# Local attention in a one-core transformer kernel: heads scored in pairs on 64 rows, probabilities at absolute key positions, one value projection per tile

## The chip, the cores and the metric

One core of a Trainium2 chip runs the whole kernel. The time is the device time of one execution in microseconds (us); the result is compared by the median of several runs. Engines: TensorE (PE for matmuls, PEld for its weight loads), VectorE (DVE), ScalarE (ACT), GpSimd (POOL), SyncE (SP, which here only issues DMAs). Each takes its own instructions in the order in which they are written; they meet by semaphores.

## The reference

The kernel computes eight sublayers on 32 sequences of 256 rows with 128 channels, each one normed and added to the rows. The change touches the attention inside one of them, L2's feed-forward slot, which is a small transformer of two layers, so that it occurs twice (depth 0 and 1):

```python
h = shift_token(x)                      # half of the channels come from the row before
q, k, v = split(h @ wqkv, 3)            # 8 heads of 64
q, k = l2norm(q) * qs, l2norm(k) * ksc
q, k = rotary_xpos(q, k)
o = local_attention(q, k, v)            # window 64: 0 <= i - j <= 64, scores scaled by 8
x = x + o @ wo
```

A row attends to itself and to the 64 rows before it. With 128 query rows in a tile, tile 0 needs keys 0 to 127 and tile 1 needs keys 64 to 255.

## The kernel before, in words

All rows stay in SBUF between stages. A stage is one block of instructions for all engines; the two stages `l2t0` and `l2t1` come from one function, `local_attn_stage`. It works through 16 turns of two sequences ("lanes"), each of two tiles of 128 rows. A *unit* is a lane, a tile and a group of four heads, so a turn has 8 units and a lane's half of it has 4. I name these by their order: A (tile 0, heads 0 to 3), B (tile 0, heads 4 to 7), C (tile 1, heads 0 to 3), D (tile 1, heads 4 to 7).

The order is written out by hand and is a software pipeline. In a unit's step TensorE first scores the *next* unit (L2412, mask added by bf16 matmuls at L2417), then waits for the exponential of its own unit, transposes its probabilities (L2526), weighs the values of the *former* unit (L2474), and then does preparing work for the sequence of the other lane: in A the q, k and v projections of tile 0 (L2436, L2441), the transposes of q and k of this lane's tile 1 (L2450) and the output projection y of an earlier tile (L2497); in B the projections of tile 1 and the transposes of o (L2489); in C the q/k transposes of the other lane's tile 0, the transposes of the next rows (L2458) and a y; in D transposes of o. All these transposes and y share two PSUM banks `pT`, taken in turn: a bank is filled when ScalarE has copied it out (semaphore `passed_copied`). Projections share the two banks of `pQ`.

ScalarE does in its own written order: the exponential (L2618), the copies of transposed probabilities (L2626), in A and B a copy and a square of q and of k (L2573, L2574) and the copies of v (L2578), then the copies of q and k transposed (L2587, L2588, L2590), of rows (L2596, L2597), of o (L2607) and y (L2611). VectorE takes the highest score and subtracts it (L2312, L2313), computes norms and the rotary products (L2265 to L2275), divides the outputs (L2293, L2294) and adds y to the rows (L2301). GpSimd raises norms to the power -1/2 (L2369) and adds the two rotary products (L2371), 1024 columns wide.

What the change touches, as it is before:

- *Scores.* A head has 64 channels, and two heads lie above each other in the 128 partitions of `kT`. The stationary `qT` has two copies, one with the upper heads zeroed and one with the lower, so that a product over all 128 partitions gives one head. The scores bank is written in two halves, `par` 0 and 1; each half has its own wait and its own signal, and VectorE treats it alone.
- *Probabilities* of tile 1 stand at columns 0 to 191, which are keys 64 to 255.
- *Values.* They are kept by blocks that tile 1 needs: keys 0 to 127, keys 64 to 127 again (on partitions 0 to 63), and keys 128 to 255. So tile 0 has four projections, q, k, v and the 64 rows once more, and tile 1 has three.

Of the kernel before, what the change touches and what calls it, by code (L numbers as in the profile page):

```python
# [11 lines left out]
P = 128  # L12
# [2084 lines left out]
def local_attn_stage(nc, core, W, depth):  # L2097
# [10 lines left out]
    with ExitStack() as ctx:  # L2108
# [33 lines left out]
        pS = S.ps("pS", [P, 2, 2, 256])  # L2142
# [4 lines left out]
        FILLS = 7  # L2147
        (weights_in, zeroed, tables_ready, fill_in_psum, fill_copied, n2_ready, inv_ready, parts_ready, sum_ready, qk_ready,
         passed_in_psum, passed_copied, scores_in_psum, below_ready, prob_ready, o_in_psum, o_ready,
         y_added) = (S.sem(s) for s in (  # L2150
             "weights_in", "zeroed", "tables_ready", "fill_in_psum", "fill_copied", "n2_ready", "inv_ready", "parts_ready",
# [3 lines left out]
        def blocks(t):  # L2155

            return [(0, 128, 0)] if t == 0 else [(64, 192, 2), (0, 64, 1)]
# [60 lines left out]
        with nc.Block() as block:  # L2218
# [14 lines left out]
            def _(eng):  # L2233
# [27 lines left out]
                def parts(i, lane, t):  # L2261
# [6 lines left out]
                    for a in range(2):  # L2268
                        q4 = raw[t][:, a, :].rearrange("p (h s d) -> p h s d", h=H, s=2)
                        r4 = rotated[t][:, a, :].rearrange("p (h s d) -> p h s d", h=H, s=2)  # L2270
                        for s in range(2):
                            eng.tensor_tensor(r4[:, :, s, :], q4[:, :, 1 - s, :],
                                              sin_f[:, t, a, s * HALF:(s + 1) * HALF].unsqueeze(1).to_broadcast([P, H, HALF]),
                                              ALU.mult)
                        ins = eng.tensor_tensor(direct[t][:, a, :].rearrange("p (h d) -> p h d", h=H),  # L2275
                                                raw[t][:, a, :].rearrange("p (h d) -> p h d", h=H),
                                                cos_f[:, t, a, :].unsqueeze(1).to_broadcast([P, H, D]), ALU.mult)
# [27 lines left out]
                def turn(i, more, last):  # L2305
                    outputs, add_y = finish(i, more, i)
                    for u, (n, t, g) in enumerate(units):
                        K = 128 + 64 * t
                        for par in range(2):
                            eng.wait_ge(scores_in_psum, i * (2 * U) + (2 * u + par + 1))  # L2310
                            two = slice(2 * par, 2 * par + 2)
                            chain.link(eng.tensor_reduce(highest[u % 2][:, two], pS[:, par, :, 0:K], AX.X, ALU.max))  # L2312
                            eng.tensor_tensor(prob[u % 2][:, two, 0:K], pS[:, par, :, 0:K],  # L2313
                                              highest[u % 2][:, two].unsqueeze(2).to_broadcast([P, 2, K]),
                                              ALU.subtract).then_inc(below_ready, 1)
# [41 lines left out]
            def _(eng):  # L2357
                chain = Chain(eng, S.p_chain)
                for n in range(2):
                    eng.memset(qT[n][:, :, :, :], 0.0).then_inc(zeroed, 1)  # L2360
                eng.wait_ge(zeroed, 2)

# [32 lines left out]
            def _(eng):  # L2395
                eng.wait_ge(weights_in, 128)

                def scores(i, u, qk_passed=None):
# [4 lines left out]
                    lo = 64 * t  # L2403
                    K = 128 + 64 * t
# [669 lines left out]
```

## Time and profile before

| | |
|---|---|
| time, median of 3 runs | 10016.84 us (10004.32 to 10019.08) |
| profiled execution, its own time | 10024.14 us |
| its span, first to last instruction | 10022.6 us |
| mean granted matrix clock | 0.920 of full speed |
| PE busy | 8334.8 us, 83% |
| VectorE busy | 6792.8 us, 68% |
| ScalarE busy | 5868.8 us, 59% |
| GpSimd busy | 1379.8 us, 14% |
| local-attention stages | 6369.7 to 7386.4 and 7627.2 to 8642.6 us |

How to read it: busy time is the union of an engine's records, and matmul records overlap, since each one is shown until its result has landed; how fast matmuls follow each other is read from their starts. An f32 matmul leaves two records, a bf16 one leaves one. In a timeline row, neighbouring records of one line are merged (x8 is eight records), and the bracket tells how long the engine stood idle before the row and what released it.

### The profile page before, as it was taken

What the parts mean: (1) busy time and instruction counts of PE and PEld (TensorE: products, weight loads), DVE (VectorE), ACT (ScalarE), POOL (GpSimd) and SP (SyncE); (2) the same over time, 40 slices, a digit from 0 to 9 for tenths busy, and PEclk for the clock granted to TensorE, in tenths of its full rate; (3) what the DMA queues carried; (4) which work ended last, traced back from release to release, by engine and by line L of the source; (5) the groups of instructions that cost most, each with busy time, mean ns of one, the idle gap of its engine ahead of it and who ended that gap; (6) DMA issues with size and microseconds to landing.
All of it is one profiled execution on the core that took longest, in us unless ns stands there. A gap on an engine that the chain in (4) does not pass through costs nothing. (4 is left out here: it accounts for less than half of the span.)

```text
span 10022.6 us, 156584 instructions
## 1 busy us (share of the span) xinstructions
PE 8334.8 (83%) x54698; PEld 5932.9 (59%) x54714; DVE 6792.8 (68%) x13940; ACT 5868.8 (59%) x10215; POOL 1379.8 (14%) x1293
## 2 busy tenths in 40 slices
PE   6887778998887888888799985688888888779985
PEld 5666665776663444444567763466665666547664
DVE  7999997775448999988622225677755666557763
ACT  6777776775337777777444432455544555337773
POOL 0000000001210000000011111334412333110001
PEclk8888888999998888888899996899999999889997
DMA  0000000000001122221200000000000000000000
GB/s 29 0 0 0 0 0 4 0 0 9 0 4 46 69 77 77 78 77 69 77 0 0 0 2 0 7 0 0 0 3 7 0 0 0 3 7 0 0 3 17
DMA packets 54618, 167.17 MB, mean 17 GB/s; under 512 B 8074, under 2 KB 31200, under 8 KB 37728
## 3 DMA queue, kind: packets, MB, share of 16 engines
q1 hardware_dynamic: 54496, 165.56, 4.6%
q8 instruction: 74, 1.21, 0.0%
q14 instruction: 48, 0.39, 0.0%
HBM read 157.13 MB, written 8.42 MB: 17 GB/s over the span
## 5 line engine op out<-in xcount | busy, mean ns | idle before, releaser
L1920 ACT ACTIVATE l1a_bond<-l1a_bond,l1a_pos 128x512 f32<-128x512 f32 x1024 | 655.6, 715 | 262.7 <-DVE l1a_bond L1661 260.2
L820 ACT ACTIVATE l1f_hT<-l1f_pH,l1f_b 128x512 f32<-128x512 f32 x512 | 352.1, 688 | 521.7 <-PE l1f_pH L768 512.9
L1661 DVE TENSOR_TENSOR l1a_bond<-l1a_a_bond,l1a_b_bond_in 128x2048 f32<-128x2048 f32 x256 | 585.9, 2288 | 33.1 <-DVE l1a_prod L1617 18.2
L395 DVE TENSOR_TENSOR_SCAN l0a_state<-l0a_decay,l0a_drive 128x1024 f32<-128x1024 f32 x256 | 584.3, 2283 | 34.2 <-ACT l0a_decay L581 34.2
L1665 DVE TENSOR_TENSOR l1a_dmg<-l1a_a_dmg,l1a_b_dmg 128x2048 f32<-128x2048 f32 x256 | 585.2, 2286 | 0.0
L1739 PEld LDWEIGHTS l1a_p<-l1a_prod,ident 128*128 128x128 f32 x4096 | 485.4, 198 | 152.5 <-issue 80.0
L494 PE MATMUL l0a_pY<-l0a_prod,ident 128*128 128x256 f32 x2048 | 563.5, 425 | 1.1 <-DVE l0a_prod L400 1.1
L2369 POOL TENSOR_TENSOR l2t_inv<-l2t_n,minus_half 128x16 f32<-128x16 f32 x128 | 386.0, 3016 | 1209.0 <-DVE l2t_n L2267 1208.8
L1739 PE MATMUL l1a_p<-l1a_prod,ident 128*128 128x128 f32 x4096 | 504.5, 283 | 55.1 <-DVE l1a_prod L1617 46.1
L776 PEld LDWEIGHTS l1f_pY<-l1f_w,l1f_hT 128*128 128x128 f32 x4096 | 496.0, 200 | 75.4 <-issue 38.3
L575 ACT ACTIVATE l0a_dta<-l0a_dt,l0a_floor,l0a_a_neg 128x255 f32<-128x255 f32 x1024 | 529.8, 594 | 3.6 <-DVEq L352 3.6
L776 PE MATMUL l1f_pY<-l1f_w,l1f_hT 128*128 128x128 f32 x4096 | 500.7, 284 | 33.7 <-DVE l1f_r L708 33.7
L1829 PE MATMUL l1a_pBond<-l1a_bond,l1a_w_bond 128*32 128x512 f32 x2048 | 309.4, 679 | 231.3 <-ACT l1a_bond L1920 225.7
L1924 ACT ACTIVATE l1a_dmg<-l1a_dmg 128x2048 f32<-128x2048 f32 x256 | 487.0, 1902 | 0.0
L494 PEld LDWEIGHTS l0a_pY<-l0a_prod,ident 128*128 128x128 f32 x2048 | 425.4, 219 | 64.6 <-DVE l0a_prod L400 1.5
L768 PE MATMUL l1f_pH<-l1f_xT,l1f_w 128*128 128x512 f32 x1024 | 460.9, 595 | 0.0
L708 DVE SCALAR_TENSOR_TENSOR l1f_r<-l1f_pY,l1f_gates,l1f_r 128x128 f32<-128x128 f32 x512 | 144.3, 345 | 428.7 <-PE l1f_pY L776 426.4
L2474 PE MATMUL l2t_pO<-l2t_v,l2t_probT 128*128 128x65 f32 (+1 forms) x3072 | 395.9, 275 | 0.0
L1328 ACT ACTIVATE l0t_prob<-l0t_pS,l0t_floor 128x128 f32<-128x128 f32 (+1 forms) x1024 | 347.3, 422 | 78.2 <-DVE l0t_floor L1040 78.1
L1328 ACT ACTIVATE l3a_prob<-l3a_pS,l3a_floor 128x128 f32<-128x128 f32 (+1 forms) x1024 | 347.3, 422 | 68.7 <-DVE l3a_floor L1040 68.2
L2474 PEld LDWEIGHTS l2t_pO<-l2t_v,l2t_probT 128*128 128x128 f32 (+1 forms) x3072 | 379.0, 193 | 9.0
L2412 PE MATMUL l2t_pS<-l2t_kT,l2t_qT 128*128 128x128 f32 (+1 forms) x2048 | 376.1, 310 | 3.6 <-ACT l2t_kT L2590 2.9
(474 smaller groups left out, 20362.8 us busy)
## 6 DMA issues: line engine op xcount, KB each, us to landing
l1a_window<-val_rows SPq DMA_DIRECT2D x128, 1024.0 KB, 4.6
val_rows<-l1a_val SPq DMA_DIRECT2D x32, 128.0 KB, 1.9
out<-rows SPq DMA_DIRECT2D x1, 4096.0 KB, 15.9
l1f_w<-L_ffn_W SPq DMA_DIRECT2D x1, 2048.0 KB
l2t_wqkv<-L_ffn_wqkv SPq DMA_DIRECT2D x2, 768.0 KB, 4.2
l0a_w_conv<-L_attn_conv_w SPq DMA_DIRECT2D x1, 1024.0 KB, 4.9
l0a_pick<-bc_pick SPq DMA_DIRECT2D x1, 1024.0 KB, 6.9
l0f_w<-L_ffn_w SPq DMA_DIRECT2D x1, 1024.0 KB, 6.8
```

The source lines that it names most:

```text
L395: chain.link(eng.tensor_tensor_scan(out=state[k][:, :, :].rearrange("p g s -> p (g s)"), data0=decay[k][:, :, :].rearrange("p g s -> p (g ...
L494: ins = eng.matmul(pY[:, half, :], core.ident[:, :], prod[w % 2][:, g, :], start=(s == 0), stop=(s == STATES - 1))
L575: ins = eng.activation(dta[k][:, g, 1:SEQ], dt[n][:, half, 1:SEQ], ACT.Relu, bias=floor[:, 0:1], scale=a_neg[:, half, first + g:first + g ...
L768: eng.matmul(pH[k % 4][:, :], w1[:, e, c * P:(c + 1) * P], S.xT[0][:, :], start=True, stop=True).then_inc(h_in_psum, 1)
L776: ins = eng.matmul(pY[e % 2][:, t * P:(t + 1) * P], hT[e % 2][:, c, t * P:(t + 1) * P], w2[:, e * FC + c, :], start=(c == 0), stop=(c == F ...
L1328: ins = eng.activation(prob[u % 2][:, r, lo:hi], pS[:, r, lo:hi], ACT.Exp, bias=floor[u % 2][:, a, r:r + 1], scale=scale)
L1661: eng.tensor_tensor(bond[b % RING][:, :, :, :], windows_of(a_bond, b), b_bond_in[:, half, :, :].unsqueeze(1).to_broadcast([P, BATCH, SEQS, ...
L1665: eng.tensor_tensor(dmg[b % RING][:, :, :, :], windows_of(a_dmg, b), b_dmg[:, half, :, :].unsqueeze(1).to_broadcast([P, BATCH, SEQS, SEQ]) ...
L1739: ins = eng.matmul(p4[:, t * P:(t + 1) * P], core.ident[:, :], prod[k][:, j, :], start=(k == 0 and j == 0), stop=(k == 1 and j == RUN - 1))
L1920: ins = eng.activation(bond[b % RING][:, j, :, :], bond[b % RING][:, j, :, :], ACT.Gelu, bias=pos[:, k:k + 1])
L1924: eng.activation(dmg[b % RING][:], dmg[b % RING][:], ACT.Gelu).then_inc(dmg_act, 1)
L2474: ins = eng.matmul(pO[:, g, hh * (D + 1):(hh + 1) * (D + 1)], probT[u % 2][0:hi - lo, b, r * P:(r + 1) * P], v[n][0:hi - lo, kb, 4 * g + h ...
```

## The change

Two heads of a pair are scored as two products of 64 rows, one on partitions 0 to 63 and one on 64 to 127 of the same `qT` and `kT`, with the tile position given; the two go to different PSUM banks. So `qT` is stored once, by one copy, and needs no zeros. The scores of a unit have one wait, one signal, one maximum and one subtraction. Probabilities stand at their absolute key columns, 0 to 255. The transposes take whole blocks of 128 keys; of block 0 of a tile-1 unit only partitions 64 to 127 are copied and used. Values are kept by tile, from one projection each, so there are six projections a lane instead of seven. The rotary products of q and k are merged, three instructions instead of six. Nothing else is changed in the order of work.

```diff
-        qT = [S.sb(f"qT{n}", [P, 2, 4, SEQ]) for n in range(2)]
-        v = [S.sb(f"v{n}", [P, 3, H, D + 1]) for n in range(2)]
-        prob = [S.sb(f"prob{k}", [P, 4, 192]) for k in range(2)]
+        qT = [S.sb(f"qT{n}", [P, 4, SEQ]) for n in range(2)]
+        v = [S.sb(f"v{n}", [P, TILES, H, D + 1]) for n in range(2)]
+        prob = [S.sb(f"prob{k}", [P, 4, SEQ]) for k in range(2)]
...
-        pS = S.ps("pS", [P, 2, 2, 256])
+        pS = S.ps("pS", [P, 4, 256])
...
-            return [(0, 128, 0)] if t == 0 else [(64, 192, 2), (0, 64, 1)]
+            return [(0, 0)] if t == 0 else [(1, 0), (0, 64)]
+        def keys(t):
+            return slice(64 * t, P + P * t)
...
-            return ([(0, 0), (1, 1)], [(2, 0, 0, 128), (3, 1, 64, 128)]) if t == 0 else ([(4, 0), (5, 1)], [(6, 2, 128, 256)])
+            return [(3 * t, 0), (3 * t + 1, 1)], 3 * t + 2
...
-                    for a in range(2):
-                        q4 = raw[t][:, a, :].rearrange("p (h s d) -> p h s d", h=H, s=2)
-                        r4 = rotated[t][:, a, :].rearrange("p (h s d) -> p h s d", h=H, s=2)
-                        for s in range(2):
-                            eng.tensor_tensor(r4[:, :, s, :], q4[:, :, 1 - s, :],
...
+                    q5 = raw[t][:, :, :].rearrange("p a (h s d) -> p a h s d", h=H, s=2)
+                    r5 = rotated[t][:, :, :].rearrange("p a (h s d) -> p a h s d", h=H, s=2)
+                    for s in range(2):
+                        eng.tensor_tensor(r5[:, :, :, s, :], q5[:, :, :, 1 - s, :],
...
-                        for par in range(2):
-                            eng.wait_ge(scores_in_psum, i * (2 * U) + (2 * u + par + 1))
-                            two = slice(2 * par, 2 * par + 2)
-                            chain.link(eng.tensor_reduce(highest[u % 2][:, two], pS[:, par, :, 0:K], AX.X, ALU.max))
-                            eng.tensor_tensor(prob[u % 2][:, two, 0:K], pS[:, par, :, 0:K],
...
+                        eng.wait_ge(scores_in_psum, i * U + (u + 1))
+                        chain.link(eng.tensor_reduce(highest[u % 2][:, :], pS[:, :, 0:K], AX.X, ALU.max))
+                        eng.tensor_tensor(prob[u % 2][:, :, keys(t)], pS[:, :, 0:K],
...
-                for n in range(2):
-                    eng.memset(qT[n][:, :, :, :], 0.0).then_inc(zeroed, 1)
...
-                    for par in range(2):
-                        before = 2 * u - 1 + par
-                        if u or not isinstance(i, int) or i:
-                            eng.wait_ge(below_ready, i * (2 * U) + before)
-                        for j in range(2):
-                            h = 4 * g + 2 * j + par
-                            eng.matmul(pS[:, par, j, 0:K], qT[n][:, par, h // 2, t * P:(t + 1) * P],
-                                       kT[n][:, h // 2, lo:lo + K], start=(j == 0), stop=True,
...
+                    if u or not isinstance(i, int) or i:
+                        eng.wait_ge(below_ready, i * U + u)
+                    for j in range(2):
+                        for par in range(2):
+                            half = slice(64 * par, 64 * par + 64)
+                            eng.matmul(pS[:, 2 * par + j, 0:K], qT[n][half, 2 * g + j, t * P:(t + 1) * P],
+                                       kT[n][half, 2 * g + j, keys(t)], start=(j == 0), stop=True,
+                                       skip_group_check=(j != 0), tile_position=(64 * par, 0))
+                    m = band[:, 0:128] if t == 0 else band[:, 128:320]
+                    for r in range(4):
+                        ins = eng.matmul(pS[:, r, 0:K], ident16[:, :], m, start=False, stop=True, skip_group_check=True)
+                    ins.then_inc(scores_in_psum, 1)
...
-                    for f, _, lo, hi in vals:
-                        at, which = fill(i, lane, f)
-                        eng.wait_ge(fill_copied, at - 1)
-                        eng.matmul(pQ[0:hi - lo, which, :], S.xT[lane][:, lo:hi], wqkv[:, 2 * L2_INNER:3 * L2_INNER],
-                                   start=True, stop=True).then_inc(fill_in_psum, 1)
+                    at, which = fill(i, lane, vals)
+                    eng.wait_ge(fill_copied, at - 1)
+                    eng.matmul(pQ[:, which, :], S.xT[lane][:, t * P:(t + 1) * P], wqkv[:, 2 * L2_INNER:3 * L2_INNER],
+                               start=True, stop=True).then_inc(fill_in_psum, 1)
...
-                                             probT[u % 2][0:hi - lo, b, r * P:(r + 1) * P],
-                                             v[n][0:hi - lo, kb, 4 * g + hh, :], start=(b == 0 and r == 0), stop=True,
-                                             skip_group_check=not (b == 0 and r == 0))
+                                             probT[u % 2][lo:P, b, r * P:(r + 1) * P], v[n][lo:P, kb, 4 * g + hh, :],
+                                             start=(b == 0 and r == 0), stop=True,
+                                             skip_group_check=not (b == 0 and r == 0), tile_position=(lo, 0))
...
-                                    ins = eng.transpose(out[0:hi - lo, r * P:(r + 1) * P], prob[u % 2][:, r, lo:hi],
+                                    ins = eng.transpose(out[:, r * P:(r + 1) * P], prob[u % 2][:, r, kb * P:(kb + 1) * P],
...
-                    if a == 0:
-                        eng.copy(qT[lane][0:64, 0, :, at_t], src[0:64])
-                        eng.copy(qT[lane][64:128, 1, :, at_t], src[64:128]).then_inc(passed_copied, 1)
-                    else:
-                        eng.copy(kT[lane][:, :, at_t], src).then_inc(passed_copied, 1)
+                    eng.copy((kT if a else qT)[lane][:, :, at_t], src).then_inc(passed_copied, 1)
...
-                                eng.copy(probT[u % 2][0:hi - lo, what[2], :], pT[which][0:hi - lo, :])\
-                                   .then_inc(passed_copied, 1)
+                                eng.copy(probT[u % 2][lo:P, what[2], :], pT[which][lo:P, :]).then_inc(passed_copied, 1)
```

## Rows read from the trace of the kernel before

**Rows 1.** Windows of two stages: length, busy of PE, PEld, DVE, ACT, POOL, clock.

```profile
6369.70:7386.40 1016.70, 873.15 (x5632) 664.03 (x5632) 725.03 (x1544) 561.80 (x1057) 399.68 (x194) 0.98 0.01 2
7627.20:8642.60 1015.40, 873.79 (x5632) 665.10 (x5632) 681.22 (x1352) 561.84 (x1057) 345.93 (x130) 0.98 0.01 2
```

**Rows 2.** Waits in the first stage: who <- for whom: us, times, longest.

```profile
PEld l2t_pT L2497 <- ACT l2t_kT L2590: 53.5, 32, 1.7
...
PEld l2t_pT L2497 <- ACT l2t_xT L2597: 31.1, 29, 1.1
```

**Rows 3.** Timeline of ScalarE, one half-turn: start us, us, what [idle before].

```profile
6992.18 0.59 ACT L2578 COPY l2t_v<-l2t_pQ 128x512 f32<-128x512 f32 x1 [0.23 <-PE l2t_pQ L2441]
6993.18 0.58 ACT L2578 COPY l2t_v<-l2t_pQ 64x512 f32<-64x512 f32 x1 [0.41 <-PE l2t_pQ L2441]
6993.77 0.58 ACT L2587 COPY l2t_qT<-l2t_pT 64x512 f32<-64x512 f32 x1
...
6994.96 0.59 ACT L2590 COPY l2t_kT<-l2t_pT 128x512 f32<-128x512 f32 x1
...
6996.96 0.63 ACT L2618 ACTIVATE l2t_prob<-l2t_prob 128x512 f32<-128x512 f32 x1
...
7003.91 0.86 ACT L2618 ACTIVATE l2t_prob<-l2t_prob 128x768 f32<-128x768 f32 x1
```

**Rows 4.** Timeline of TensorE's matmuls in the same half-turn.

```profile
6979.02 1.16 PE L2497 MATMUL l2t_pT<-l2t_wo,l2t_oT 128*128 128x128 f32 x8 [0.83 <-ACT l2t_xT L2597]
...
6991.01 2.13 PE L2441 MATMUL l2t_pQ<-l2t_wqkv,l2t_xT 128*128 128x512 f32 x4 [0.32 <-ACT l2t_sq L2574]
6993.07 1.09 PE L2450 MATMUL l2t_pT<-ident,l2t_direct 128*128 128x128 f32 x8
6995.60 1.16 PE L2497 MATMUL l2t_pT<-l2t_wo,l2t_oT 128*128 128x128 f32 x8 [1.44 <-ACT l2t_kT L2590]
6996.60 0.82 PE L2412 MATMUL l2t_pS<-l2t_kT,l2t_qT 128*128 128x192 f32 x4
6997.25 0.33 PE L2417 MATMUL l2t_pS<-l2t_band,l2t_ident 128*128 128x192 bf16 x2
6997.41 0.84 PE L2412 MATMUL l2t_pS<-l2t_kT,l2t_qT 128*128 128x192 f32 x4
...
6998.26 0.60 PE L2526 MATMUL l2t_pT<-ident,l2t_prob 128*128 128x128 f32 x4
...
7003.19 0.82 PE L2412 MATMUL l2t_pS<-l2t_kT,l2t_qT 128*128 128x192 f32 x4
...
7004.89 1.09 PE L2526 MATMUL l2t_pT<-ident,l2t_prob 128*128 128x128 f32 x8
...
7009.80 0.94 PE L2497 MATMUL l2t_pT<-l2t_wo,l2t_oT 128*128 128x128 f32 x6 [0.83 <-ACT l2t_xT L2597]
```

**Rows 5.** Timeline of TensorE in an earlier stage that scores 32-row pairs.

```profile
1995.20 0.81 PE L1250 MATMUL l0t_pL<-l0t_xT,l0t_wk 128*128 128x256 f32 x3
1995.94 0.92 PE L1184 MATMUL l0t_pS<-l0t_kT,l0t_qT 32*128 32x128 f32 x8
1996.80 0.40 PE L1188 MATMUL l0t_pS<-l0t_mask,l0t_ident 128*128 128x128 bf16 x4
```

**Rows 6.** Timeline of VectorE in the half-turn of rows 3.

```profile
6982.94 0.28 DVE L2301 TENSOR_TENSOR l2f_rows<-l2f_rows,l2t_y 128x128 f32 x1
...
6984.38 0.42 DVE L2313 TENSOR_TENSOR l2t_prob<-l2t_pS,l2t_highest 128x256 f32<-128x256 f32 x1
...
6997.21 2.01 DVE L2301 TENSOR_TENSOR l2f_rows<-l2f_rows,l2t_y 128x128 f32 x1 [0.99 <-ACT l2t_y L2611]
```

**Rows 7.** Timeline of GpSimd in the same half-turn.

```profile
6983.53 2.36 POOL L2371 TENSOR_TENSOR l2t_direct<-l2t_direct,l2t_rotated 128x1024 f32<-128x1024 f32 x1
...
6996.72 2.35 POOL L2371 TENSOR_TENSOR l2t_direct<-l2t_direct,l2t_rotated 128x1024 f32<-128x1024 f32 x1
```

**Rows 8.** Window over part of the last stage, columns as in rows 1.

```profile
9739.00:9944.00 205.00, 120.77 (x628) 100.22 (x627) 85.00 (x384) 77.58 (x145) 42.62 (x96) 0.80 0.00 0
```

More of the change, by code:

```diff
@@ L2402, in scores @@
                         eng.wait_ge(passed_copied, qk_passed + 1)
-                    lo = 64 * t
-                    K = 128 + 64 * t
-                    for par in range(2):
-                        before = 2 * u - 1 + par
-                        if u or not isinstance(i, int) or i:
-                            eng.wait_ge(below_ready, i * (2 * U) + before)
-                        for j in range(2):
-                            h = 4 * g + 2 * j + par
-                            eng.matmul(pS[:, par, j, 0:K], qT[n][:, par, h // 2, t * P:(t + 1) * P],
-                                       kT[n][:, h // 2, lo:lo + K], start=(j == 0), stop=True,
-                                       skip_group_check=(j != 0))
-                        m = band[:, 0:128] if t == 0 else band[:, 128:320]
-                        for j in range(2):
-                            ins = eng.matmul(pS[:, par, j, 0:K], ident16[:, :], m, start=False, stop=True,
-                                             skip_group_check=True)
-                        ins.then_inc(scores_in_psum, 1)
+                    K = P + 64 * t
+                    if u or not isinstance(i, int) or i:
[10 more added lines that the diff above has]
+                    ins.then_inc(scores_in_psum, 1)
                 def bank(at, which):
@@ L2465, in weigh @@
                     if g == 0:
-                        eng.wait_ge(fill_copied, fill(i, n, FILLS - 1 if t else 3)[0] + 1)
+                        eng.wait_ge(fill_copied, fill(i, n, 3 * t + 2)[0] + 1)
                         if u or not isinstance(i, int) or i:
                             eng.wait_ge(o_ready, i * 4 + u // 2)
-                    for b, (lo, hi, kb) in enumerate(blocks(t)):
+                    for b, (kb, lo) in enumerate(blocks(t)):
                         eng.wait_ge(passed_copied, first_prob + (b + 1))
@@ L2519, in turn @@
                             if what[0] == "prob":
-                                lo, hi, _ = blocks(t)[what[2]]
+                                kb, _ = blocks(t)[what[2]]
                                 at, which = place(what)
@@ L2565, in _ @@
                 eng.wait_ge(tables_ready, 1)
-                eng.wait_ge(zeroed, 2)
                 def fills(i, lane, t):
@@ L2574, in fills @@
                         eng.activation(sq[t][:, a, :], pQ[:, which, :], ACT.Square).then_inc(fill_copied, 1)
-                    for f, j, lo, hi in vals:
-                        at, which = fill(i, lane, f)
-                        eng.wait_ge(fill_in_psum, at + 1)
-                        eng.copy(v[lane][0:hi - lo, j, :, 0:D], pQ[0:hi - lo, which, :].rearrange("p (h d) -> p h d", h=H))\
-                           .then_inc(fill_copied, 1)
+                    at, which = fill(i, lane, vals)
+                    eng.wait_ge(fill_in_psum, at + 1)
+                    eng.copy(v[lane][:, t, :, 0:D], pQ[:, which, :].rearrange("p (h d) -> p h d", h=H))\
+                       .then_inc(fill_copied, 1)
                 def turned(lane, t, a, place):
@@ L2615, in turn @@
                     for u, (n, t, g) in enumerate(units):
-                        K = 128 + 64 * t
-                        eng.wait_ge(below_ready, i * (2 * U) + (2 * u + 2))
-                        eng.activation(prob[u % 2][:, :, 0:K], prob[u % 2][:, :, 0:K], ACT.Exp, scale=8.0)\
+                        eng.wait_ge(below_ready, i * U + (u + 1))
+                        eng.activation(prob[u % 2][:, :, keys(t)], prob[u % 2][:, :, keys(t)], ACT.Exp, scale=8.0)\
                            .then_inc(prob_ready, 1)
```

25 lines of the change are left out of this document (12 added, 13 removed).

## The prediction, made before the changed kernel was run

> **What bounds the kernel now.** I began with the stages: the change touches only the two local-attention stages, and a view by windows gives each its length. They take 1016.7 and 1015.4 us with the matrix clock granted at 0.98 [rows 1]; together they are 2032 of 10022.6 us, and nothing outside them can move. Each runs 16 turns, a turn is two like halves of four units, so 32 half-turns a stage. One half-turn, read from one y projection to the next in the matrix engine's timeline, is 7009.80 - 6979.02 = 30.78 us [rows 4].
>
> Next, which engine sets it. In the first stage the matmul records cover 873 of 1016.7 us [rows 1], so TensorE is not simply full; the view of waits shows it stopping for ScalarE's copies out of the two passing banks: 53.5 us for kT before the y projection and 31.1 us for xT [rows 2]. Read beside each other, the two timelines are a ping-pong: TensorE fills a bank, ScalarE empties it, and both keep a written order. VectorE, GpSimd and the DMAs are late nowhere except where named below. So a saved instruction counts only where it sits on that zigzag. I call the units of a half-turn A (tile 0, heads 0-3), B (tile 0, heads 4-7), C and D (tile 1).
>
> **The change part by part.**
>
> *The fourth value projection (unit A).* Before, four 512-column records of values run from 6991.01, and the q/k transposes start only at 6993.07 [rows 4]; ScalarE's copy of the 64-row values runs at 6993.18 and pushes the first qT copy to 6993.77 [rows 3]. Two of the four records and that copy go. Four records and the first load take 2.06; the second pair waited for the second square as well, and ran 1.0 of it. The transposes then start at about 6992.05 and their q half is ready 0.7 later, at 6992.75, as it was from 6993.07 to 6993.77. The ordinary value copy ends at 6992.77 [rows 3], so qT starts at 6992.78: **0.99 us**. What is late next is that value copy, level with the transposes.
>
> *One qT copy for two (unit A).* Two 64-row copies run from 6993.77 to 6994.96, where kT begins [rows 3]. A 128-row copy of the same 512 columns took 0.59 (kT), and 64 rows took 0.58, so one goes entirely: 1.19 - 0.59 = **0.60 us**. kT's end releases the y projection at 6995.60 [rows 2, 4], so both terms reach TensorE: y starts 1.59 earlier.
>
> *The same in unit C.* There the row transposes wait for qT, the xT copies follow kT on ScalarE, and the end of the last xT copy releases y [rows 2, 4]. One copy less: **0.59 us**.
>
> *Scores side by side.* Before, a tile-1 unit's scores are eight f32 records of 192 columns and four bf16 mask records. Four of the first take 6997.25 - 6996.60 = 0.65, so 0.163 each; two masks 0.16, 0.08 each; from the first to the next transposes 6998.26 - 6996.60 = 1.66 [rows 4]. Two 64-row products beside each other do not occur before. The nearest row is another layer's scores, 32-row pairs in f32 under the same tile argument: eight records (four of 128, four of 256 columns) start at 1995.94 and the masks follow at 1996.80, 0.86 later [rows 5]. At 0.11 a 128-column record (eight in the 1.00 us from 6995.60 to 6996.60, with a first load that nothing hides [rows 4]), one after the other is 4 x 0.11 + 4 x 0.22 = 1.32; as pairs it is 0.66, and 0.20 are left for the unhidden load and the switch back to 128 rows. So pairs do run at once. The switch in I take as 0.09: three 256-column records from 1995.20 would stream 0.65 [rows 5]. New tile-1 scores: 0.09 + 4 x 0.163 + 0.20 + 4 x 0.08 + 0.02 = 1.29, against 1.66; tile-0 scores 0.09 + 0.44 + 0.20 + 0.24 = 0.97.
>
> What counts is where TensorE, and not ScalarE, is late. In unit B scores end last: the exponential ends at 6997.59, and the transposes start at 6998.26 [rows 3, 4]. There 1.66 becomes 1.29: **0.37 us**. The cover is the exponential: 0.12 after its end is the earliest start (C: 7004.77 to 7004.89 [rows 3, 4]), 6997.71, so at most 0.55 could be had. In units C, D and A the transposes start right behind the exponential, as in that pair of rows, and the exponential stands behind ScalarE copies that do not move; shorter scores there are worth **nothing**. From both sides: if pairs gave nothing and the switches were paid, tile-1 scores would be 1.94, B loses 0.28 and C 0.24 (there scores start at 7003.19, 1.70 ahead of the transposes [rows 4]), and D and A, read likewise, just fit.
>
> *VectorE.* Two maxima and two subtractions replace four, wide ones for narrow, six rotary multiplies become three. All sum to less, since each merged pair saves a start. But now the scores of a unit wait for all of the former unit's subtraction, not half of it; queued behind that wait on TensorE are the unit's transposes. Tightest is the wait at the end of D: that subtraction now ends at 6984.80 [rows 6]; the shorter parts and one wide pair bring it to about 6984.1, and the scores of B would start at about 6984.3, since everything from C on comes 0.59 earlier. It holds by 0.2, and has 0.4 behind it until the exponential. Cost nothing; 0.2 us if VectorE gains nothing.
>
> *At no cost:* absolute key positions (same element counts; the 64-row transposes become 128-row ones at the same 0.11 spacing), the weighing of the last 64 keys on rows 64-127 (already a 64-row product), one GpSimd zeroing less at the start, beside the weight DMAs.
>
> *Sum.* 0.99 + 0.60 + 0.59 + 0.37 = 2.55 us a half-turn. Full half-turns are 31 a stage; the prologue saves about 1.6 and the last half 0.6. Both stages: 62 x 2.55 + 4.4 = 162.5. The profiled execution took 10024.14 us (span 10022.6), 7.3 above the median of the runs, 10016.84; so 9861.6 on its own scale and **9854** on that of the median.
>
> **The rivals.**
>
> *Pairs do not run at once.* 64-row tiles are not 32-row tiles, and against it speaks only rows 5. Then 2.18 - 0.52 = 1.66 a half-turn, 107 in all: 9909.
>
> *The residual addition meets GpSimd's addition in unit D.* VectorE's addition of y takes 0.28 at 6982.94 but 2.01 at 6997.21, and the second ends with GpSimd's 1024-wide addition, which runs from 6996.72 to 6999.07 [rows 6, 7]. At 6982.94 it is done 0.31 before the like addition starts at 6983.53. If the new order makes it slip by over 0.31, it is held until about 6985.7, the maxima of A come after it, and A's exponential starts some 2.2 late: 2.55 - 2.2 = 0.35 a half-turn, 9991. Against it: the multiplies ahead of it on VectorE get shorter, while GpSimd's start hangs on an instruction ahead of them. In unit B y comes 1.59 earlier and the collision should vanish, off the path.
> The Trainium skill (SBUF — State Buffer, "Who interferes with whom") says that a VectorE instruction with two SBUF inputs and a GpSimd instruction that reads SBUF share a port as an exclusive lock, held by whoever issues first. The 2.01 agrees.
>
> *The matrix clock falls (the slower side).* TensorE gets less to do per turn. In one other stage the granted clock averages 0.80, where matmul records cover 121 of 205 us [rows 8]. Of the new 28.2 us half-turn about 19 are paced by TensorE (30.78 less ScalarE's and the shortened parts); at clock c they become 19/c. Break-even is 19(1/c - 1) = 2.55, c = 0.88; at 0.80 the half-turn loses 4.75 - 2.55 = 2.2: 62 x 2.2 = 136, 10153. Against it: the two stages are granted 0.98 with longer standstills than they would then have [rows 1]: the 1.44 us before y [rows 4] becomes about 0.9.
> The Trainium skill (TensorE: Matmul & The Clock Gate, "HAM oscillation — how this bites in real kernels") says that waits between bursts of matmuls make the chip halve the clock, which would speak for this rival.
>
> *The removed copies were covered anyway.* Then about 10010. The 1.44 us idle before y, ended by kT in 32 half-turns [rows 2, 4], speaks against it.
>
> **How the numbers follow.** Forecast 0.62, its own range 9838 to 9872; small new waits, 9872 to 9895: 0.08; pairs not at once, 9895 to 9925: 0.10; better than 9838, where B reaches its cover and the collision in B frees more: 0.03; collision in D 0.07; clock 0.06; covered anyway 0.04. The range 9830 to 9925 holds the first four, 0.83. About 0.2%, 20 us, is what a measurement can tell from no change. Faster by more: 0.83 and most of the collision's 0.07, 0.89. Within: 0.05. Slower: 0.06.
>
> **What would show it.** In the changed trace the half-turn should be about 28.2 us. The copy of values should be directly followed by one 128-row qT copy, 0.59 long; y should start some 3.0 us after the third projection's start, where it was 4.59. Eight 64-row score records should start in four pairs, about 0.85 from first to mask in tile 1. In B the idle before the transposes should be near zero, in C, D and A their start 0.12 behind an exponential. The addition of y should be 0.28 in both places. The forecast is wrong if score records of two row halves start one after the other, if a new wait on the subtraction stops TensorE before the scores, or if the granted clock in the stages leaves 0.98.

## The result, and the profile after

The changed kernel takes 9838.44 us (median of four runs, 9837.22 to 9842.90), the kernel before 10017.96 beside it (10004.32 to 10028.23): a ratio of 0.9823, 95% interval 0.9808 to 0.9837. The forecast was 9854, its own range 9838 to 9872; the result lies 0.44 us inside the lower edge. The execution profiled after spans 9837.8 us, that before 10022.6. The two local-attention stages gave 88.1 and 89.0 us of this, 177.1 together; all other stages went from 7990.6 to 7982.9, which no edit explains: 6.8 of these 7.7 us lie behind the second local-attention stage, where the clock stood at its lower level (1.2 GHz) for 229 us and not for 240.

The windows of the two stages after [rows 1], columns as there (length, PE, PEld, DVE, ACT, POOL, clock):

```profile
6369.00:7297.00 928.00, 801.06 (x5568) 591.73 (x5568) 636.86 (x1094) 505.41 (x960) 412.52 (x192) 0.98 0.01 2
7538.00:8465.00 927.00, 801.49 (x5568) 591.89 (x5568) 599.90 (x904) 505.69 (x961) 358.90 (x128) 0.98 0.01 2
```

TensorE lost 72 us of records a stage, ScalarE 56, and the clock stayed at 0.98. The waits of the first stage that answer to [rows 2]:

```profile
PEld l2t_pT L2489 <- ACT l2t_kT L2576: 32.4, 32, 1.0
...
PEld l2t_pT L2489 <- ACT l2t_xT L2583: 31.1, 29, 1.1
```

The wait for kT fell from 53.5 to 32.4 in the same 32 places; that for xT did not move, since in C the whole chain simply comes earlier. ScalarE in one half-turn after [rows 3] (start, duration, what, idle before):

```profile
6853.89 0.59 ACT L2568 COPY l2t_v<-l2t_pQ 128x512 f32<-128x512 f32 x1 [0.24 <-PE l2t_pQ L2433]
6854.37 0.59 ACT L2576 COPY l2t_qT<-l2t_pT 128x512 f32<-128x512 f32 x1
6854.85 0.60 ACT L2576 COPY l2t_kT<-l2t_pT 128x512 f32<-128x512 f32 x1
...
6856.94 0.63 ACT L2603 ACTIVATE l2t_prob<-l2t_prob 128x512 f32<-128x512 f32 x1
...
6863.44 0.86 ACT L2603 ACTIVATE l2t_prob<-l2t_prob 128x768 f32<-128x768 f32 x1
6865.11 1.19 ACT L2611 COPY l2t_probT<-l2t_pT 128x512 f32<-128x512 f32 x2 [0.82 <-PE l2t_pT L2518]
```

From the start of v's copy to that of kT's it is 0.96 us; before it was 6994.96 - 6992.18 = 2.78 [rows 3]. Read the starts and not the durations: three copies of 0.59 stand 0.48 apart, so they overlap. TensorE in the same half-turn [rows 4]:

```profile
6840.79 1.16 PE L2489 MATMUL l2t_pT<-l2t_wo,l2t_oT 128*128 128x128 f32 x8 [0.83 <-ACT l2t_xT L2583]
...
6846.60 0.71 PE L2406 MATMUL l2t_pS<-l2t_kT,l2t_qT 64*128 64x128 f32 x8
...
6848.46 2.04 PE L2466 MATMUL l2t_pO<-l2t_v,l2t_probT 128*128 128x65 f32 x16
...
6852.72 1.12 PE L2433 MATMUL l2t_pQ<-l2t_wqkv,l2t_xT 128*128 128x512 f32 x2 [0.32 <-ACT l2t_sq L2565]
6853.69 1.04 PE L2442 MATMUL l2t_pT<-ident,l2t_direct 128*128 128x128 f32 x8
6855.50 1.16 PE L2489 MATMUL l2t_pT<-l2t_wo,l2t_oT 128*128 128x128 f32 x8 [0.78 <-ACT l2t_kT L2576]
6856.59 0.92 PE L2406 MATMUL l2t_pS<-l2t_kT,l2t_qT 64*128 64x192 f32 x8
6857.44 0.50 PE L2411 MATMUL l2t_pS<-l2t_band,l2t_ident 128*128 128x192 bf16 x4
6857.78 0.60 PE L2518 MATMUL l2t_pT<-ident,l2t_prob 128*128 128x128 f32 x4
...
6864.42 1.09 PE L2518 MATMUL l2t_pT<-ident,l2t_prob 128*128 128x128 f32 x8 [0.26 <-ACT l2t_prob L2603]
...
6868.74 0.49 PE L2489 MATMUL l2t_pT<-l2t_wo,l2t_oT 128*128 128x128 f32 x2 [0.83 <-ACT l2t_xT L2583]
```

The half-turn is 6868.74 - 6840.79 = 27.95 us, where it was 30.78. A good ruler for it is the time from one exponential to the next, as medians over a stage, because it tells the units apart and a slowed stretch here and there does not move it. All kernels run, with the time at the lower clock in each of the two stages, from the clock records cut at the stage's ends:

```
                     A     B     C     D    sum   stages (us)      low clock   time (us)
before             11.51  6.91  7.29  5.04  30.75  1016.7 + 1015.4   45 + 43   10017.96
after               9.70  6.53  6.70  5.04  27.97   928.6 +  926.4   42 + 40    9838.44
e1 half by half     9.70  6.54  6.70  5.04  27.98   931.0 +  926.8   48 + 44    9843.79
e2 two q copies    10.40  6.53  7.28  5.04  29.25   986.0 +  989.7   93 + 109   9962.73
e3 fourth project. 10.80  6.53  6.70  5.04  29.07   963.3 +  976.4   45 + 76    9926.69
e4 values last      8.87  6.14  6.74  5.04  26.79   899.6 +  893.0   62 + 50    9767.45
e5 same half        9.70  7.18  6.87  5.06  28.81   965.2 +  966.8   62 + 69    9915.95
e6 narrow           9.75  6.53  6.70  5.04  28.02   943.1 +  944.4   70 + 75    9883.42
e7 q by columns     9.77  6.53  6.76  5.04  28.10   930.6 +  930.6   38 + 44    9845.74
e8 prob. in full    9.70  6.53  6.70  5.04  27.97   927.4 +  926.8   40 + 44    9843.03
e9 y early          9.30  6.53  5.91  5.08  26.82   917.1 +  908.5   95 + 79    9810.54
e10 = e4 and e9     8.47  6.14  5.96  5.08  25.65   863.2 +  861.7   54 + 55    9718.09
e11 = e6 again      9.76  6.53  6.70  5.05  28.04   949.9 +  936.1   87 + 51    9876.93
```

A to D are medians of the first stage, taken for each lane and the two averaged, since the lanes differ by up to 0.1; a stage has 31 full half-turns. The expectation of e11 counted clock records whole, by their start: its 106, 75 and 25 us are 63, 72 and 41 here. The times of e4, e10 and e11 are medians of four runs, those of the other experiments single runs.

### The profile page after: what moved, and what is told of

It reads as the page before. It is cut to its first block and busy times, and to the rows that moved or that the text cites. A ratio compares the mean times of both kernels' runs of the same rounds, so it can differ in the third digit from the quotient of the medians.

```text
span 9837.8 us, 154520 instructions
## 1 busy us (share of the span) xinstructions
PE 8183.8 (83%) x54586; PEld 5781.8 (59%) x54586; DVE 6622.6 (67%) x13044; ACT 5750.0 (58%) x10023; POOL 1404.2 (14%) x1289
## 5 line engine op out<-in xcount | busy, mean ns | idle before, releaser
L2366 POOL TENSOR_TENSOR l2t_inv<-l2t_n,minus_half 128x16 f32<-128x16 f32 x128 | 420.0, 3281 | 1025.4 <-DVE l2t_n L2271 1025.2
L579 ACT ACTIVATE l0a_drive<-l0a_drive,l0a_tiny 128x1024 f32<-128x1024 f32 x256 | 292.5, 1143 | 118.0 <-DVE l0a_drive L359 118.0
```

## The experiments

**e1, the products written half by half.**

```diff
-                    for j in range(2):
-                        for par in range(2):
+                    for par in range(2):
+                        for j in range(2):
```

> The changed kernel with the score products of a unit written half by half: both head pairs on rows 0 to 63 first, then both on rows 64 to 127, so that neighbours mostly share a row half. Theory (products on different row halves run at once, and scores count where TensorE is late): only one neighbouring pair is on different halves, so the f32 scores of a tile-1 unit take about seven to eight slots of 0.163 us instead of four, 0.5 to 0.65 more, those of a tile-0 unit 0.33 to 0.44 more. In unit B nearly all of it is late (0.45 to 0.6), in C the idle 0.26 before the transposes covers a part (0.2 to 0.4), in D 0.20 is covered (0.1 to 0.25), in A all of it: 0.8 to 1.2 us a half-turn, 50 to 75 in all: 9888 to 9913. Rival (the shorter scores come from half the rows, not from running at once): the order makes no difference, 9838, and records of the two halves start as before.

The 50 to 75 us that the theory gave did not come: every unit is within 0.01 us. TensorE in unit B of e1:

```profile
6853.55 0.93 PE L2406 MATMUL l2t_pS<-l2t_kT,l2t_qT 64*128 64x192 f32 x8
6854.41 0.50 PE L2411 MATMUL l2t_pS<-l2t_band,l2t_ident 128*128 128x192 bf16 x4
```

The mask follows after 0.86, where it was 0.85, and the eight records still start in pairs, 0.013 us apart where it was 0.007. So the order written in the kernel does not decide whether two halves run beside each other; whether the build or the engine pairs them, the trace does not tell. e1 can't tell either what pairing is worth; e5 can.

**e5, both products on the same half.**

```diff
-                            half = slice(64 * par, 64 * par + 64)
+                            half = slice(0, 64)
...
-                                       skip_group_check=(j != 0), tile_position=(64 * par, 0))
+                                       skip_group_check=(j != 0), tile_position=(0, 0))
```

> Both heads of a score pair are read from rows 0 to 63 with the same tile argument, so nothing can lie side by side. The scores of the upper heads are left out: those of the lower ones are computed twice in their place. The rest is as in the changed kernel. First theory (the two row halves run at once, and that is what unit B gained): the f32 records of a tile-1 unit go from 4 x 0.163 to 8 x 0.163, 0.65 more, those of a tile-0 unit 0.44 more. In B nothing stands idle before the transposes, so the whole 0.65 shows; in C 0.26 idle covers part, about 0.39 shows; in D 0.20 covers part of 0.44, 0.24 shows; in A 0.32 covers, 0.12 shows. About 1.4 us a half-turn, 62 of them 87 us: about 9925, and B longer by 0.6. Rival (unit B gained because fewer rows are loaded or because the written order changed, not because of pairs): B stays at 6.53 and the time within 10 us of 9838.

B went from 6.53 to 7.18, 0.65 as the first theory has it. TensorE in unit B of e5, against 6856.59 to 6857.78 after:

```profile
6850.02 1.56 PE L2406 MATMUL l2t_pS<-l2t_kT,l2t_qT 64*128 64x192 f32 x8
6851.52 0.50 PE L2411 MATMUL l2t_pS<-l2t_band,l2t_ident 128*128 128x192 bf16 x4
6851.86 0.60 PE L2518 MATMUL l2t_pT<-ident,l2t_prob 128*128 128x128 f32 x4
```

Eight records, now 0.163 apart one by one, take 1.50 to the mask where they take 0.85 in pairs: 0.65 is four records of 0.163. The pairs are shown, and so is their price. The prediction put the kernel without pairs 0.28 above the kernel before in B; it is 7.18 - 6.91 = 0.27. C and D grew by 0.17 and 0.02 rather than 0.39 and 0.24: more covered them than the idle time in front of the transposes; what it was isn't shown.

**e2 and e3, two of the removed parts put back, each alone.** In e2 q is copied as two halves of 64 rows, in A and in C; in e3 a fourth projection of 64 rows and its copy come back in A (the copy's result isn't used).

```diff
+                    if a == 0:
+                        eng.copy(qT[lane][0:64, :, at_t], src[0:64])
+                        eng.copy(qT[lane][64:128, :, at_t], src[64:128]).then_inc(passed_copied, 1)
...
```

> The changed kernel with the copy of q transposed written as two again, rows 0 to 63 and rows 64 to 127. Theory as predicted (one copy is worth its length, 0.60 in unit A and 0.59 in C): 1.19 us a half-turn, 74 in all: 9912, and the stretch from A's exponential to B's grows by 0.60. Second theory (the copy on rows 64 to 127 besides keeps its neighbours from overlapping: copies that follow each other start 0.48 apart in the changed kernel, and 0.59 apart around that copy before): A's stretch grows by 0.70, C's by 0.59, 80 in all: 9918. Rival (the copy was covered): 9838.

```diff
...
+                    if t == 0:
+                        at, which = fill(i, lane, 3)
+                        eng.wait_ge(fill_in_psum, at + 1)
+                        eng.copy(again[lane][0:64, :, :], pQ[0:64, which, :].rearrange("p (h d) -> p h d", h=H))\
...
```

> The changed kernel with the fourth projection of tile 0 again: the 64 rows once more, copied by ScalarE into a buffer that nothing reads. Theory as predicted: 0.99 us a half-turn in A alone, 61 in all: 9900. Second theory (as far as the value copy then no longer overlaps with the q copy behind it): 1.11, 69 in all: 9907. Rival (the projection lay beside other waits): below 0.3 a half-turn, 9838 to 9857.

e2 gave A +0.70 and C +0.58, e3 gave A +1.10 and nothing elsewhere. Together A lost 1.80 of the 1.81 that the change had gained in it. ScalarE in unit A of e2:

```profile
6851.19 0.59 ACT L2568 COPY l2t_v<-l2t_pQ 128x512 f32<-128x512 f32 x1 [0.24 <-PE l2t_pQ L2433]
6851.67 0.58 ACT L2577 COPY l2t_qT<-l2t_pT 64x512 f32<-64x512 f32 x1
6852.26 0.58 ACT L2578 COPY l2t_qT<-l2t_pT 64x512 f32<-64x512 f32 x1
6852.86 0.58 ACT L2580 COPY l2t_kT<-l2t_pT 128x512 f32<-128x512 f32 x1
```

and of e3:

```profile
6868.03 0.58 ACT L2574 COPY l2t_v<-l2t_pQ 128x512 f32<-128x512 f32 x1 [0.23 <-PE l2t_pQ L2434]
6869.04 0.58 ACT L2579 COPY l2t_again<-l2t_pQ 64x512 f32<-64x512 f32 x1 [0.42 <-PE l2t_pQ L2439]
6869.62 0.58 ACT L2587 COPY l2t_qT<-l2t_pT 128x512 f32<-128x512 f32 x1
6870.10 0.59 ACT L2587 COPY l2t_kT<-l2t_pT 128x512 f32<-128x512 f32 x1
```

v to kT is 1.67 in e2 and 2.07 in e3, against 0.96: 0.71 and 1.11, which is what A grew by. A 64-row copy costs more than its own 0.58, since the next copy starts 0.58 to 0.60 behind it and not 0.48. The times rose by more than the units do: e2 by 124 where 62 x 1.28 = 79, e3 by 88 where 62 x 1.10 = 68. Of e2's rest about 25 lie in units during which the clock was low (below).

**e7 and e8, which copies overlap.** e7 copies q in two parts again, but by columns; e8 copies all 128 rows of the second probability block where the change copies rows 64 to 127.

```diff
+                        eng.copy(qT[lane][:, 0:2, at_t], src[:, 0:2])
+                        eng.copy(qT[lane][:, 2:4, at_t], src[:, 2:4]).then_inc(passed_copied, 1)
...
```

> The copy of q in two parts again, but each over all 128 rows and half of the columns. Two copies by rows cost 0.70 in A where 0.59 was reckoned, and each copy beside one that starts at row 64 came 0.59 to 0.60 after the one before it, where the changed kernel's come at 0.48. First theory (a copy that starts at row 64 does not overlap with its neighbours, one that starts at row 0 does): the parts come about 0.26 apart, the chain of three copies is at most 0.15 longer, A and C grow by at most 0.15 each, 62 x 0.3 = 19 at most: 9838 to 9857. Rival (any second copy out of the same bank loses the overlap): the chain is longer by 0.3 or more, A and C by 0.3 each, about 9876 or more.

```diff
-                                eng.copy(probT[u % 2][lo:P, what[2], :], pT[which][lo:P, :])
+                                eng.copy(probT[u % 2][:, what[2], :], pT[which][:, :])
```

> The second of the two copies of the turned probabilities of a tile-1 unit covers all 128 rows instead of rows 64 to 127. Two copies of 1024-byte rows took 1.06 in the kernel before (rows 0 to 63 second) and take 1.19 now (rows 64 to 127 second). First theory (a copy that starts at row 64 does not overlap with the one ahead of it): the pair falls to 1.06 or less although it moves more, and the time falls only if ScalarE is late there, by at most 0.13 in two units of a half-turn, 62 x 0.26 = 16: 9822 to 9838. Rival (the number of rows counts, or what stands behind does): the pair stays at 1.19 or grows, and the time does not fall.

ScalarE in unit A of e7:

```profile
6853.98 0.59 ACT L2568 COPY l2t_v<-l2t_pQ 128x512 f32<-128x512 f32 x1 [0.24 <-PE l2t_pQ L2433]
6854.46 0.38 ACT L2577 COPY l2t_qT<-l2t_pT 128x256 f32<-128x256 f32 x1
6854.72 0.39 ACT L2578 COPY l2t_qT<-l2t_pT 128x256 f32<-128x256 f32 x1
6854.98 0.62 ACT L2580 COPY l2t_kT<-l2t_pT 128x512 f32<-128x512 f32 x1
```

and the pair of probability copies in e8:

```profile
6860.57 1.07 ACT L2611 COPY l2t_probT<-l2t_pT 128x512 f32<-128x512 f32 x2 [0.82 <-PE l2t_pT L2518]
```

The split by columns costs 1.00 against 0.96 and 0.07 in A; the same bytes split by rows cost 0.70. In e8 the pair takes 1.07 though it moves more, against 1.19 after: start to start 0.48 and not 0.61 (medians of 128 pairs). Both rivals fell. The theory is too narrow too: it lets copies that start at row 0 overlap, but behind a copy of rows 0 to 63 a copy that starts at row 0 comes 0.58 (e3) or 0.59 [rows 3] later as well. No unit got shorter in e8, so ScalarE isn't late there.

**e6 and e11, VectorE's narrow shapes put back** (maxima and subtractions in two halves, six rotary multiplies); e11 is e6 run again.

```diff
+                        for par in range(2):
+                            two = slice(2 * par, 2 * par + 2)
+                            chain.link(eng.tensor_reduce(highest[u % 2][:, two], pS[:, two, 0:K], AX.X, ALU.max))
+                            ins = eng.tensor_tensor(prob[u % 2][:, two, keys(t)], pS[:, two, 0:K],
...
+                        ins.then_inc(below_ready, 1)
```

> The changed kernel with VectorE's old shapes: maxima and subtractions in two halves of two heads (the signal after the second, as now), and six narrow rotary multiplies for three wide ones. First theory (VectorE's merging was worth nothing, it lies beside the ping-pong of TensorE and ScalarE): 0 to 0.3 us a half-turn, 9838 to 9857, units B, C and D within 0.05 of 6.53, 6.70, 5.04 or a little above through the later exponential, A within 0.25. Rival (the wide VectorE instructions are part of the gain, since the exponential waits for the subtraction): a second pair of instructions costs its starts in each of four units, about 0.35 each, 1.4 a half-turn, about 9925.

> The same kernel as e6, to see whether its 45 us over the changed kernel recur. There the half-turn's usual length rose by 0.05 only (62 x 0.05 = 3 us), but the two stages took 32 more and showed 106 us more at the lower clock. If the low clock belongs to this order of work, the time is again about 9880 and the low-clock stretches are again about 75 us a stage; if it was chance of that execution, 9842 to 9857 with about 25 us a stage.

The units did as the first theory has it (A +0.05 in e6 and +0.06 in e11, the rest at most 0.01), and the time did not: 9876.93 (9870.95 to 9881.86), 38 more than after, and it recurs. Of the 42 us between the two profiled executions 31 lie in the two stages, of which the units account for 4, and 14 behind the second stage, where the clock was low for 246 us and not 229; the rest, ahead of and between the two stages, is 3 shorter. TensorE at the end of D in e11:

```profile
6847.67 0.66 PE L2485 MATMUL l2t_pT<-ident,l2t_o 128*128 128x128 f32 x4
6848.87 0.88 PE L2410 MATMUL l2t_pS<-l2t_kT,l2t_qT 64*128 64x128 f32 x8 [0.55 <-DVE l2t_prob L2317]
...
6850.94 3.71 PE L2470 MATMUL l2t_pO<-l2t_v,l2t_probT 128*128 128x65 f32 x16
```

This is the wait that the prediction called tightest. It is back in every half-turn, 0.55 and 0.48 by turns, and no unit pays for it directly, since the exponential covers it. But here the 16 records behind it take 3.71 and not 2.04. The windows of e11 before and behind it, columns as in the stages' windows:

```profile
6842.00:6849.30 7.30, 6.11 (x54) 5.32 (x56) 7.13 (x19) 3.49 (x8) 4.75 (x2) 1.00 0.00 0
6849.30:6859.50 10.20, 10.20 (x36) 6.84 (x33) 4.70 (x13) 2.94 (x6) 2.33 (x3) 0.50 0.00 0
```

The clock fell from 1.00 to 0.50, and TensorE's records left no gap from there on.

**e4, e9 and e10, a better version.** e4 puts the third projection behind the q/k transposes and its copy behind kT's, so that it fills a part of the standstill before y; e9 lets y wait only for its own bank; e10 does both. A part of e4's edit, then e9's:

```diff
+                            if late and what[-2] == "y":
+                                project(ahead, lane, u % HALF_U, "v")
+                                late = False
                             if what[0] == "qk" and what[3] == 0:
...
-                        eng.wait_ge(passed_copied, at)
+                        eng.wait_ge(passed_copied, at if i is None else at - 1)
```

> A new order on top of the changed kernel: in units A and B the value projection and its copy come after the q/k transposes (A) or the transposes of o (B) and their copies, no longer ahead of them; nothing else moves. If the written order of the two engines is what bounds the half-turn, as the ping-pong says: in A TensorE need not wait for the square of q before the transposes, and ScalarE copies qT and kT right behind the square of k: kT about 0.85 us earlier, and y with it; in B the copy of o follows the square of k at once, and the exponential of C comes 0.2 to 0.4 earlier. 1.05 to 1.25 us a half-turn, 65 to 78 in all: 9760 to 9773. Rival (the half-turn is bounded by VectorE and GpSimd by now): within 0.2 us a half-turn, 9826 to 9850. Rival (the values come too late for the weighing): slower than 9850.

> The changed kernel, with one wait less strict: the y projection waits only until the bank that it writes has been copied out (the pass before the last), not for the last pass of the other bank too; its input oT was copied earlier still. In A, y now starts at 6855.50 behind kT's copy, and TensorE stands 0.78 before it; the transposes before it end at about 6854.72 and the qT copy at 6854.95, so y can start 0.5 earlier. In C, y stands behind the xT copies; the row transposes end at about 6868.1 and y starts there, 0.6 earlier. First theory (what still ends last is the ping-pong at y): 62 x 1.1 = 68 less, about 9770. Rival (the exponential or the scores' wait for the subtraction comes last as soon as y moves): under 0.3 a half-turn, 9820 or more. Clock rival: TensorE stands less, so nothing more in low clock.

> The edits of e4 (the value projection and its copy behind y) and e9 together. If they are independent: 70.9 (e4) and about 68 less than 9838, about 9700. Rival (both move the same exponential of unit B forward, so in A only one of them counts): C's 0.6 remains and A's 0.5 is gone, 9730. Second rival (the granted clock falls for longer in the stages, as it did where the half-turn got longer): 20 to 40 more than either.

e4 takes 9767.45 us (9762.94 to 9772.65), 0.9757 of the kernel before (0.9740 to 0.9773). A fell by 0.83, B by 0.39. Y in A of e4, and the scores at the end of D in e9:

```profile
6863.92 1.16 PE L2492 MATMUL l2t_pT<-l2t_wo,l2t_oT 128*128 128x128 f32 x8 [0.53 <-ACT l2t_kT L2587]
```
```profile
6842.86 1.21 PE L2406 MATMUL l2t_pS<-l2t_kT,l2t_qT 64*128 64x128 f32 x8 [0.62 <-DVE l2t_prob L2314]
```

e9 shortened A by 0.40 and C by 0.79, 1.15 in all with D 0.04 longer, where 1.1 was reckoned: 71 us over 62. But the time fell by 28 only. A wait on the subtraction came up at the end of D in it, 0.62 and 0.54 by turns, and 174 us at the lower clock where the changed kernel has 82; the expectation's clock rival had it at nothing more. In e10 the two add up: 2.32 less a half-turn, where 1.18 and 1.15 were alone; the rival that only one counts in A fell. It takes **9718.09 us** (9708.31 to 9734.07), 0.9707 of the kernel before (0.9690 to 0.9723), and beats both kernels; it is 18 above the 9700 of independent edits, and 14 of this lie in units during which the clock was low. TensorE around y in its units A and C:

```profile
6871.12 1.04 PE L2445 MATMUL l2t_pT<-ident,l2t_direct 128*128 128x128 f32 x8
6872.00 1.02 PE L2436 MATMUL l2t_pQ<-l2t_wqkv,l2t_xT 128*128 128x512 f32 x2
6873.06 1.16 PE L2492 MATMUL l2t_pT<-l2t_wo,l2t_oT 128*128 128x128 f32 x8
...
6884.68 0.44 PE L2453 MATMUL l2t_pT<-ident,l2t_xn 128*128 128x128 f32 x2 [0.24 <-ACT l2t_qT L2587]
6885.17 1.16 PE L2492 MATMUL l2t_pT<-l2t_wo,l2t_oT 128*128 128x128 f32 x8
```

Neither y has idle time before it any more. What is late next is the subtraction at the end of D (0.54 and 0.61 by turns before the scores).

## Why the prediction came out right, and by how much it was off

*What bounds it.* Right: the ping-pong between TensorE and ScalarE. Every copy put back on that zigzag (e2, e3) showed in full, and what lies beside it (the second probability copy in e8) showed nothing.

*Unit A.* 1.59 forecast (0.99 + 0.60), 1.81 measured. This is the mis-sized term, and in both halves for one reason: a removed copy was priced at its duration, with the next one starting where its neighbour ends, but neighbours of 128 rows start 0.48 apart and those beside a 64-row copy 0.58 to 0.61. The projection was worth 1.10 (e3), the q copy 0.70 (e2). [Rows 3] show only copies beside a 64-row one, 0.59 from start to start at 0.58 long; a pair that overlaps was not among the quoted rows, though the trace of the kernel before has them (the two probability copies of a tile-1 unit start 0.48 apart, median of 128). The forecast's own range held the result by luck: 0.44 us is less than the runs of one kernel are apart (9837.22 to 9842.90).

*Unit C.* 0.59 forecast and measured, by luck, since two things cancel: the chain from qT to kT fell by 0.71, and the first xT copy, which then waits for the row transposes, gave 0.12 back (kT starts at 6867.31 and xT at 6867.94 after, 0.63, against 0.50 in e2).

*Scores, unit B.* 0.37 forecast, 0.38 measured. Pairs do run at once (e5). From y's start to the first score record it went from 1.00 [rows 4] to 6856.59 - 6855.50 = 1.09, the 0.09 allowed for the switch; from there to the transposes from 1.66 to 6857.78 - 6856.59 = 1.19, where 1.29 was forecast with the 0.09 in it. The 0.85 from the first record to the mask was forecast from the 0.86 of [rows 5].

*D, and VectorE.* No gain in D, as forecast. The wait on the whole subtraction held: it ends at 6845.76 + 0.69 = 6846.45, and the scores start at 6846.60 without idle time; it held by 0.15, where 0.2 was forecast. VectorE after, at the end of D and in B:

```profile
6844.85 0.28 DVE L2304 TENSOR_TENSOR l2f_rows<-l2f_rows,l2t_y 128x128 f32 x1
...
6845.76 0.69 DVE L2314 TENSOR_TENSOR l2t_prob<-l2t_pS,l2t_highest 128x512 f32<-128x512 f32 x1
...
6857.40 0.28 DVE L2304 TENSOR_TENSOR l2f_rows<-l2f_rows,l2t_y 128x128 f32 x1
```

GpSimd's additions after:

```profile
6845.90 2.35 POOL L2368 TENSOR_TENSOR l2t_direct<-l2t_direct,l2t_rotated 128x1024 f32<-128x1024 f32 x1
...
6858.44 2.36 POOL L2368 TENSOR_TENSOR l2t_direct<-l2t_direct,l2t_rotated 128x1024 f32<-128x1024 f32 x1
```

The addition of y is done 0.77 ahead of GpSimd's in D, and in B the 2.01 [rows 6] became 0.28: the collision rival did not come. The reason given against it is only a part of this: of the 0.46 by which the margin grew from 0.31, shorter multiplies gave 0.20, and GpSimd's power, 3.28 us long where it was 3.02, gave 0.26. Nor was it needed: in e11, with the narrow multiplies, the margin is 0.30, and y's addition takes 0.28 in both places. (The end of a held addition was put 0.2 early: 6983.53 + 2.36 = 6985.89 [rows 7], not 6985.7.) "Cost nothing" for VectorE was right for the changed kernel. With VectorE's gain taken away the forecast was 0.2 us a half-turn, 12 us; the units of e11 lost 0.07, 4 us, and its two stages 31, by a way that the forecast did not have: the wait comes back, and the clock falls behind some of these waits.

*The clock.* As a rival it was priced as a fall over whole stages, to 0.80, and that came in no kernel. It comes in short stretches instead. The middle of the first stage in the changed kernel, in e2 and in e9, one window each:

```profile
6400.00:7270.00 870.00, 766.47 (x5407) 565.93 (x5408) 614.12 (x1047) 489.18 (x931) 399.58 (x184) 1.00 0.00 0
```
```profile
6400.00:7330.00 930.00, 790.05 (x5434) 588.77 (x5434) 619.52 (x1051) 529.72 (x996) 399.47 (x184) 0.97 0.00 0
```
```profile
6400.00:7265.00 865.00, 792.91 (x5462) 588.06 (x5460) 615.77 (x1052) 494.17 (x937) 399.50 (x184) 0.97 0.00 0
```

What such time costs can be read unit by unit, without the first and the last two half-turns of a stage. In e6, e9, e10 and e11 every unit that meets no low clock keeps the median length of its place and lane, to 0.1 us in all. Those that meet it take 16.5, 33.4, 13.6 and 13.8 us more in the two stages, for 37.5, 75.1, 30.7 and 30.7 us at the lower level: 0.44 to 0.45 us for each. So it is the clock, and not a lost term, that makes these half-turns longer than their units. In e3, e4 and e5 no low clock falls in this part; what their stages took beyond 62 times the difference of the sums (17, 11 and 25 us) lies in the first and last half-turns, where the clock is low for a while in every kernel, and its cause isn't shown.

In the same half-turns the clock falls 33 times in e6, e9, e10 and e11, each time within 0.51 us after the start of scores that had waited for the subtraction at the end of D. The Trainium skill (TensorE: Matmul & The Clock Gate, "HAM oscillation — how this bites in real kernels") says that waits between bursts of matmuls make the clock fall. These falls agree, as far as each comes behind a wait. But the wait is there in all 224 of these half-turns, and 191 pass at the full clock. e2 has 25 falls without it, each 0.9 to 1.5 us after the start of y in C, which had waited 0.83 for xT; the changed kernel has the same 0.83 and no fall there. And before the change TensorE stood 1.44 in each half-turn at 0.98. So a wait's length alone does not decide, and which waits do stays open.

*The sum.* 0.23 more a half-turn than forecast, times 62, is 14.3 of the 14.6 us that the two stages gave beyond the forecast (177.1 against 162.5). On the scale of the profiled executions the miss is 22.2 (9861.6 against 9839.38); the other 7.7 lie outside the stages.

## What to carry to other kernels

Where two engines empty and fill banks in turn, price a removed instruction by the distance from its neighbours' starts and not by its duration, and look whether what remains overlaps. When the units come out as reckoned and the time doesn't, look whether the units that got longer are those during which the clock was low, before looking for a lost term. A standstill that is left after a change is the place for the next one: here a projection moved into it and a looser wait gave two thirds as much again as the change itself.

## What the runs showed of the hardware

- ScalarE copies of 512 columns from PSUM, each 0.58 to 0.60 long, start 0.48 apart where 128 rows follow 128 rows, or rows 0 to 63 follow 128 rows. They start 0.58 to 0.61 apart where 128 rows follow rows 0 to 63 (e3) or rows 64 to 127 (e2), where rows 64 to 127 (e2) or rows 0 to 63 [rows 3] follow rows 0 to 63, and where rows 64 to 127 follow 128 rows (0.61, after). So a 64-row copy saves nothing over one of 128 rows and can cost 0.1 to each neighbour.
- Matmuls on 64 rows of two different halves run at once even when all those of one half are written ahead of the other's (e1), in pairs 0.013 us apart. Eight records of 192 columns then take 0.85 us to the mask behind them, and 1.50 on one half (e5).
- A microsecond at the lower clock made these half-turns 0.44 to 0.45 us longer (e6, e9, e10, e11).
